# A graph layer: feed-forward by sorted token slots, K and Q with nodes on partitions

## What was changed

- Feed-forward: the shared expert alone is computed for all nodes, in the same five blocks, with its output and the sum x1 as rows (nodes on partitions). The gate's picks are turned into a slot for each node on VectorE and TensorE: eleven blocks of 128 slots, each of one expert only. GpSimd gathers the normalised rows by slot from DRAM, TensorE transposes them and applies the chosen expert (its weights addressed by a register), and the result is added to gathered rows of the sum and scattered to the output. The unchosen expert's constant, relu(b1) @ w2 plus the biases, is computed once for each expert.
- K, Q, the projection up and the layer norm have nodes on partitions and 512 features as columns.
- Sum of K times V: the matrix P = K-transpose times normalised x (scaled by K's norm) is formed, and then multiplied by W_v and summed; V and the transposes of W_v are gone.
- The loops of the edge stage are unrolled, and the feed-forward's weights are loaded at chunk 36 instead of after the chunks.

```diff
+NS = -(-N // 128) + 1
...
+        def kq(i):
+            return i % 8 // 4, 2 * (i // 8) + i % 4 // 2, i % 2
+        EVAC_AT = [1 + 24 * i // 40 for i in range(4 * T)]
+        NORM_AT = EVAC_AT[4 * T - 5] + 1
+        P_AT = [27 + 5 * e // 4 for e in range(KD)]
+        GF_AT = P_AT[KD - 1] + 1
...
-            with sp.Fori(1, KD // 2) as i:
-                for k in range(2):
-                    alone(sp, w_pe, KD + 2 * i + k - 1)
-                    load_w(2 * i + k, W_v, wraw[:, k, :], wv_ld[k])
...
+                if q == P_AT[KD - 1] + 1:
+                    sp.wait_ge(p_pe, 2 * KD)
+                    sp.dma_start(wraw[:, :, :], W_up.rearrange("(k p) d -> p k d", p=128)).then_inc(up_here, 16)
+                    sp.dma_start(sw1s, sw1.rearrange("(k p) h -> p k h", p=128)).then_inc(sw_here, 16)
+                    sp.dma_start(sw2s, sw2.rearrange("(k p) d -> p k d", p=128)).then_inc(sw_here, 16)
+                    for e in range(2):
+                        sp.dma_start(w1s[:, e], w1[e].rearrange("(k p) h -> p k h", p=128)).then_inc(w_here, 16)
+                        sp.dma_start(w2s[:, e], w2[e].rearrange("(k p) d -> p k d", p=128)).then_inc(w_here, 16)
...
+            def rows_of_slot(s):
+                if s >= 3:
+                    pool.wait_ge(sT_pe, 2 * (s - 2))
+                g.indirect_dma_start(xs_s[s % 3], None, x2_d[:, :],
+                                     bass.IndirectOffsetOnAxis(tok_i[:, s:s + 1], 0)).then_inc(xs_got[s % 3], 16)
+            def sums_of_slot(s):
+                if s >= 3:
+                    pool.wait_ge(out_stored, 16 * (s - 2))
+                g.indirect_dma_start(z_s[s % 3], None, z_d[:, :],
+                                     bass.IndirectOffsetOnAxis(tok_i[:, s:s + 1], 0)).then_inc(z_got[s % 3], 16)
+            def store_slot(s):
+                pool.wait_ge(y_dve, 2 * s + 2)
+                if s:
+                    pool.wait_ge(out_stored, 16 * s)
+                g.indirect_dma_start(out[:, :], bass.IndirectOffsetOnAxis(tok_i[:, s:s + 1], 0), z_s[s % 3], None).then_inc(out_stored, 16)
...
+            def take_half(i):
+                kind, t, h = kq(i)
+                to = Qrow[t % 2] if kind else Krow[t]
+                if kind and t >= 2:
+                    act.wait_ge(q_stored[t % 2], 32 * (t // 2))
+                act.wait_ge(kq_pe, i + 1)
+                a.copy(to[:, 512 * h:512 * h + 512], ps[i % 4][0:PR, :])
+                a.activation(ps[i % 4][0:PR, :], ps[i % 4][0:PR, :], ACT.Square,
+                             accum_out=ssq[:, kind, h, t:t + 1]).then_inc(kq_act, 1)
...
+            def scale_x(t):
+                if t in (0, 8):
+                    dve.wait_ge(xs_here[t // 8], 32)
+                mean = mr[:, 0].rearrange("p b k -> p (b k)")[:, t:t + 1]
+                TS(xs[:, t, :], xs[:, t, :], mean, inv[:, 0, t:t + 1], ALU.subtract, ALU.mult).then_inc(xs_dve, 1)
+            def products(e):
+                dve.wait_ge(wv_here[e % 2], 16 * (e // 2 + 1))
+                for h in range(2):
+                    w = Wv_rows[e % 2][:, 512 * h:512 * h + 512]
+                    dve.wait_ge(p_pe, 2 * e + h + 1)
+                    STT(w, ps[(2 * e + h) % 4][:, :], 1.0 / N, w, ALU.mult, ALU.mult,
+                        accum_out=gfh[:, h, e:e + 1]).then_inc(p_dve, 1)
...
-                    TT(KVb[:, e, :], ps[e % 2][:, 0:BR], vb[:, e % 2, :], ALU.mult).then_inc(kv_dve, 1)
-                dve.wait_ge(norm_act, 1 + b + 1)
-                at.link(TS(nrm[:, 0:BR], nrm[:, 0:BR], 1e-12, None, ALU.max))
-                at.link(v.reciprocal(nrm[:, 0:BR], nrm[:, 0:BR]))
-                for e in range(KD):
-                    last = STT(KVb[:, e, :], KVb[:, e, :], 1.0, nrm[:, 0:BR], ALU.mult, ALU.mult, accum_out=gpart[:, e:e + 1])
-                at.link(last)
-                TT(gacc[:, :], gacc[:, :], gpart[:, :], ALU.add).then_inc(block_dve, 1)
...
+            def mix_rows(t):
+                b, k = t // 2, t % 2
+                dve.wait_ge(q_here[k], 32 * (b + 1))
+                at.link(STT(qrow[k], qrow[k], inv[:, 1, t:t + 1], gf_b, ALU.mult, ALU.mult))
+                dve.wait_ge(x_here[b % 2], 64 * (b // 2 + 1))
+                TT(xz[b % 2][:, k], xz[b % 2][:, k], qrow[k], ALU.add).then_inc(xq_dve, 1)
+            def add_up(t):
+                b, k = t // 2, t % 2
+                dve.wait_ge(xq_dve, t + 1)
                 for h in range(2):
+                    half = xz[b % 2][:, k, 512 * h:512 * h + 512]
+                    dve.wait_ge(up_pe, 2 * t + h + 1)
+                    TT(half, half, ps[h][0:PR, :], ALU.add).then_inc(x1_dve, 1)
+            def normalise_x1(t):
+                row_t = xz[t // 2 % 2][:, t % 2]
+                for h in range(2):
+                    dve.wait_ge(x1_dve, 2 * t + h + 1)
+                    at.add(v.bn_stats(lst[:, h, :], row_t[:, 512 * h:512 * h + 512]))
+                at.wait()
+                at.link(v.bn_aggr(lmv[:, :], lst[:, :, :].rearrange("p a s -> p (a s)")))
+                TS(lvr[:, 0:1], lmv[:, 1:2], 1e-5, None, ALU.add).then_inc(var_dve, 1)
+                dve.wait_ge(dev_act, t + 1)
+                at.link(v.reciprocal(lvr[:, 2:3], lvr[:, 1:2]))
+                if t >= 2:
+                    dve.wait_ge(x2_stored[t % 2], 32 * (t // 2))
+                    dve.wait_ge(xT2_pe, 2 * (t - 1))
+                TS(x2row[t % 2], row_t, lmv[:, 0:1], lvr[:, 2:3], ALU.subtract, ALU.mult).then_inc(x2_dve, 1)
+            def score_gate(t):
+                dve.wait_ge(x2_dve, t + 1)
+                STT(qrow[t % 2], x2row[t % 2], 1.0, gate_b[1], ALU.mult, ALU.mult,
+                    accum_out=gate[:, t:t + 1]).then_inc(g_dve, 1)
+            def add_shared(t):
+                b, k = t // 2, t % 2
+                for h in range(2):
+                    half = xz[b % 2][:, k, 512 * h:512 * h + 512]
+                    dve.wait_ge(ys_pe, 2 * t + h + 1)
+                    TT(half, half, ps[6 + h][0:PR, :], ALU.add).then_inc(z_dve, 1)
...
+            def add_routed(s):
+                e = dve.value_load(exp_i[0:1, s:s + 1], min_val=0, max_val=1)
+                if s == 0:
+                    dve.wait_ge(other_act, 4)
+                z = z_s[s % 3]
+                dve.wait_ge(z_got[s % 3], 16 * (s // 3 + 1))
+                at.link(TT(z, z, other[:, bass.ds(e, 1), :].rearrange("p a d -> p (a d)"), ALU.add))
+                for h in range(2):
+                    half = z[:, 512 * h:512 * h + 512]
+                    dve.wait_ge(y_pe, 2 * s + h + 1)
+                    TT(half, half, ps[6 + h][:, :], ALU.add).then_inc(y_dve, 1)
...
-                    for w, to in ((0, ps[k][:, 0:BR]), (1, ps[k][:, BR:2 * BR]), (2, ps[2 + k][:, 0:BR])):
-                        last = chain(to, [(wt[:, w, c, e * 128:e * 128 + 128], XB[:, c, :]) for c in range(KD)])
-                    last.then_inc(kvq_pe, 1)
...
-                        last = mm(ps[4][:, 0:2 * BR], ones[:, :], sq[:, s % 2, :], start=s == 0, stop=s == KD - 1)
...
+            for i in range(4 * T):
+                kind, t, h = kq(i)
+                b, k = t // 2, t % 2
+                if i % 8 == 0:
+                    pe.wait_ge(xb_here[b % 2], 16 * (b // 2 + 1))
+                if i >= 4:
+                    pe.wait_ge(kq_act, i - 3)
+                chain(ps[i % 4][0:PR, :], [(XB[b % 2][:, c, PR * k:PR * k + PR], wt[:, kind, c, 512 * h:512 * h + 512])
+                                           for c in range(KD)]).then_inc(kq_pe, 1)
+            for i in range(2 * KD):
+                e, h = i // 2, i % 2
+                pe.wait_ge(kq_act, 4 * T - 3 + i) if i < 4 else pe.wait_ge(p_dve, i - 3)
+                for t in range(T):
+                    if e == 0 and h == 0:
+                        if t == 0:
+                            pe.wait_ge(kq_act, 4 * T)
+                        pe.wait_ge(xs_dve, t + 1)
+                    last = mm(ps[i % 4][:, :], Krow[t][:, e * 128:e * 128 + 128], xs[:, t, 512 * h:512 * h + 512],
+                              start=t == 0, stop=t == T - 1)
+                last.then_inc(p_pe, 1)
...
-                mm(to[:, 0:PR], xrow[:, 0, cut], ident[0:PR, 0:PR], start=True, stop=False)
-                mm(to[:, PR:BR], xrow[:, 1, cut], ident[0:PR, 0:PR], start=False, stop=False)
-                chain(to[:, 0:BR], [(wraw[:, k, cut], gT[:, k, bass.ds(b * BR, BR)]) for k in range(2)], start=False).then_inc(x1_pe, 1)
...
-            def feed_forward(b, odd, more):
...
-                    chain(ps[j % 2][:, 0:BR], [(w1s[:, x, k, c:c + 128], x2T[odd][:, k]) for k in range(KD)]).then_inc(h_pe, 1)
...
-                    steps = [(w2s[:, j // 4, j % 4, e * 128:e * 128 + 128], hT[:, j]) for j in range(12)]
...
+            def project_up(t):
                 for h in range(2):
+                    if t:
+                        pe.wait_ge(x1_dve, 2 * t - 1 + h)
```

(184 more changed lines are left out.)

704 lines of the change are left out of this document (345 added, 359 removed).

## The computation

```python
xn = layernorm(x)
x = x + gnn(xn, edge_index, ...) + mix(xn)      # gnn ends in out @ W_up, 256 -> 1024
x = x + ffn(layernorm(x))

def mix(x):                                     # W_q, W_k, W_v are 1024 x 1024
    Q = l2norm(x @ W_q.T); K = l2norm(x @ W_k.T); V = x @ W_v.T
    return Q * (sum(K * V, over nodes) / N)

def ffn(xf):                                    # 1024 -> 512 -> 1024, three experts
    top1 = argmax(softmax(xf @ gate_w.T))       # 2 routed experts
    masked = xf[None] * one_hot(top1).T[:, :, None]
    h = relu(masked @ w1 + b1)                  # for both; the unchosen one sees zeros: relu(b1)
    routing = (h @ w2 + b2).sum(over experts)
    return routing + relu(xf @ sw1 + sb1) @ sw2 + sb2
```

## Where the time went without the edit

| what | value |
| --- | --- |
| time, median of 3 runs (range) | 1502.91 us (1501.37 to 1503.65) |
| profiled execution: its own time, its span | 1496.5 us, 1494.5 us |
| mean granted TensorE clock in it | 0.869 |
| busy: TensorE, VectorE, ScalarE, GpSimd | 1148.4, 928.4, 620.6, 495.7 us |
| moved by DMA | 144.59 MB |

### Profiler output for the unedited kernel

How to read it: one execution, slowest core, us unless ns; L and a number is a source line. 1 busy time by engine, 2 the same in 40 slices (tenths; PEclk the granted TensorE clock), 3 DMA queues, 4 the chain that set the end, 5 groups by cost and what they waited for, 6 DMA issues and landing times.

```text
span 1494.5 us, 17968 instructions
## 1 busy us (share of the span) xinstructions
PE 1148.4 (77%) x5021; PEld 955.5 (64%) x5022; DVE 928.4 (62%) x1121; ACT 620.6 (42%) x2183; POOL 495.7 (33%) x525
## 2 busy tenths in 40 slices
PE   2659466849876875976878038649999989999997
PEld 2548355738755764864766013238889878898886
DVE  3536189999999999999999924463422323333101
ACT  2113267786777677677676525300101001011000
POOL 3270377775765767567564000000000000000000
PEclk9879788889997997998899555569999999999998
DMA  6696544453444445345443574110100001000000
GB/s 188 118 145 206 166 133 115 118 152 111 107 117 138 107 107 164 92 107 134 119 109 76 180 252 170 48 69 1 59 29 28 32 29 58 7 22 0 28 0 28
DMA packets 83479, 144.59 MB, mean 97 GB/s; under 512 B 35517, under 2 KB 52861, under 8 KB 82136
## 3 DMA queue, kind: packets, MB, share of 16 engines
q1 hardware_dynamic: 59256, 81.25, 17.8%
q0 software_dynamic: 24160, 62.60, 17.3%
HBM read 119.06 MB, written 24.74 MB: 96 GB/s over the span
## 4 chain that ended last, share of the span: by engine, by line
PE 37%; DVE 31%; issue 16%; DMA 6%; POOL 3%; SPq 3%; ACT 1%; ACTq 1%; DVEq 1%; POOLq 0%
PE ps L1102 32%; DVE arena L842 7%; DVE sc L843 7%; DVE arena L841 7%; POOL arena L485 2%; PE ps L1235 2%; DMA arena<-in_L_mix_W_q_dram 2%; DVE blk L877 1%; DMA arena<-in_L_mix_W_k_dram 1%; DVE blk L882 1%; DMA arena<-in_x_dram 1%; DMA f_d<-arena 1%; DMA xnT_d<-WT 1%; ACTq L631 1%; ACT vb L633 1%
## 5 line engine op out<-in xcount | busy, mean ns | idle before, releaser
L1102 PE MATMUL ps<-blk,WT 128*128 128x250 f32 x3264 | 736.4, 387 | 100.8 <-DVE blk L877 97.6
L1102 PEld LDWEIGHTS ps<-blk,WT 128*128 128x128 f32 x3264 | 639.9, 197 | 209.2 <-issue 130.1
L485 POOL DMA_INDIRECT arena<-xl_tab,TAB x420 | 398.1, 948 | 127.9 <-issue 127.9
L588 ACT ACTIVATE arena<-arena,sc 128x64 f32<-128x64 f32 x1680 | 405.6, 333 | 1.4
L859 DVE TENSOR_REDUCE oo<-arena 128x256 f32<-128x2560 f32 x42 | 199.2, 4744 | 1.5 <-issue 0.7
L1102 PE MATMUL ps<-arena,WT 128*128 128x250 f32 x576 | 130.3, 384 | 3.6 <-issue 3.6
L1102 PEld LDWEIGHTS ps<-arena,WT 128*128 128x128 f32 x576 | 112.6, 196 | 17.9 <-issue 4.0
L841 DVE TENSOR_TENSOR arena<-arena,ps 128x2560 f32<-128x2560 f32 x42 | 118.1, 2811 | 2.4 <-issue 2.2
L842 DVE SCALAR_TENSOR_TENSOR arena<-arena,ps 128x2560 f32<-128x2560 f32 x42 | 118.5, 2821 | 1.4
L843 DVE TENSOR_REDUCE sc<-arena 128x40 f32<-128x2560 f32 x42 | 118.4, 2820 | 1.4
L1064 DVE SCALAR_TENSOR_TENSOR arena<-ps,b2s,arena 128x250 f32<-128x250 f32 x40 | 19.1, 478 | 148.1 <-PE ps L1102 148.1
(11 more groups left out here) (242 smaller groups left out, 940.9 us busy)
## 6 DMA issues: line engine op xcount, KB each, us to landing
arena<-in_x_dram SPq DMA_DIRECT2D x10, 1000.0 KB
WT<-in_L_ffn_w_dram SPq DMA_DIRECT2D x4, 2048.0 KB, 17.4
arena<-xl_tab,TAB POOLq DMA_INDIRECT x420, 2.8
q_d<-blk SPq DMA_DIRECT2D x5, 1125.0 KB, 6.4
arena<-q_d SPq DMA_DIRECT2D x5, 1125.0 KB, 5.1
o_d<-oo SPq DMA_DIRECT2D x42, 128.0 KB, 1.7
xnT_d<-WT SPq DMA_DIRECT2D x5, 1000.0 KB, 11.0
blk<-xnT_d SPq DMA_DIRECT2D x5, 1000.0 KB, 6.8
```

What stands on the lines that cost most here:

```text
L485: g.indirect_dma_start(XL[:, r, j, :], None, xl_tab[:, :], bass.IndirectOffsetOnAxis(TAB[:, q, j:j + 1], 0)).then_inc(xl_here[r], 16)
L588: last = a.mul(m, m, sc[:, r, j, h:h + 1])
L1102: last = mm(out_ap, l, r, start=start and n == 0, stop=stop and n == len(pairs) - 1)
```

## A guess before measuring

The prediction took TensorE to bound the feed-forward and VectorE the edge stage. From 1503 us it took 80 (feed-forward), 17 (edge stage) and 3 (W_v transposes), giving about 1403 us, range 1368 to 1448.

## Measured

Run time went down by 8.6%.

The changed kernel takes 1372.89 us (median of 4 runs, 1371.67 to 1379.95) against 1502.81 us of the kernel before (median of 4 runs): a ratio of 0.9142, 95% interval 0.9113 to 0.9171, or 130 us less. The forecast was 1403 us with a range of 1368 to 1448. The profiled execution of the changed kernel has a span of 1378.2 us (the others had 1369.4 to 1371.9), so the two traces differ by 116.3 us. The profiled execution before was 6 us faster than its median and the one after 7 us slower; that is the rest of the 130 us.

A forecast was written before the change was run, and what follows sets the result against it.

The forecast's parts named there:

- TensorE's work: Feed-forward: fewer products, the identity products gone and about 130 more transposes take some 115 us of work off TensorE.
- 35 us given back for new waits: Feed-forward: layer-norm start, per-block waits on x and z, first gather and last scatter return 35 us, leaving net -80 us.
- The edge chunks: Edge stage: near 45 us of K times V work leaves VectorE, about 28 us comes back, net -17 us.
- the work brought back: Edge stage, VectorE: scaling x and sixteen products with W_v add about 28 us.
- W_v's transposes: Before the edge chunks: dropping these transposes may start the edges a little sooner, counted as -3 us.
- The strongest way to end slower: Edge chunks: TensorE at half clock under K-transpose-times-x stalls VectorE, for about 1600 us; chance of slower overall 0.06.

## Looking back

### Why the prediction was right, and where its terms were off

**Direction and size.** A gain of 100 us was forecast, 130 us were measured, inside the stated range. The main cause is that TensorE, which sets the pace of the feed-forward in both kernels, has 108.3 us less to do there (484.2 us busy before, 375.9 us after), because the chosen expert alone is computed for slots of sorted tokens. The direct proof: with the slot blocks' products formed twice (22 passes of 128 slots, where both experts for all tokens would need 20), the kernel took 1526.0 us, 153 us more. Two passes less would be about 1498 us, an estimate, level with the kernel before. The wide layout by itself makes a column of product at most 2% cheaper than in the kernel before and would not have paid.

That the total came out this near is in part luck. By the two traces the feed-forward gave 32 us more than forecast and the edge chunks 23 us less, and the two errors offset each other.

**TensorE's work, forecast 115 us less, measured 108 us less.** The method was right: price a product by the trace of the kernel before (0.44 us for 250 columns), scale by columns and count products. Slot blocks: 158 us forecast, 154.9 measured; shared expert: 142 and 145.4; constants: 18 and 18.9 with their bias products.

**The step that failed: 35 us given back for new waits.** This is the mis-sized term. It counted waits that the new feed-forward would have (a start, the reload of x, a last scatter), and not those that the old one had. The new ones came near the figure: TensorE idles 30.8 us in the feed-forward after, 9.9 us of it in the start and 14.1 us behind its last product. But it had idled 34.9 us before, 18.6 us of it waiting ahead of sums over partitions and 10.7 us behind its last product. Nothing was to be given back, and the stage gained 112.5 us, not 80. The waits on the reload of x were there, 8 us for each of three blocks, but on VectorE, which has slack: TensorE waited about 1 us for each, and with x reloaded sooner, tile by tile, the time went from 1348.2 to 1346.2 us, which is not clear of noise.

**The edge chunks, forecast 17 us less, measured 6 us more in the two traces.** That VectorE sets this stage was right: without the product of K and x and all that belongs to it the kernel took 1343.0 us, 30 us less, which is VectorE's share and one wait, although some 150 us of TensorE work left. VectorE's own work fell by 20.1 us (634.8 to 614.7 us); the work brought back was put at 28 us, and its main parts, the scaling of x and the products with W_v, measured 19.3 us. The sum left out two things of VectorE's idle time. First, the short gaps between its instructions fell from 23.8 to 10.5 us; the edge loops are unrolled now, but no run undid that alone. Second, and larger, the change brings 39.5 us of long waits. Two of them are on transfers that stand too late: 11.7 us for x, asked for one chunk ahead of its use while it took about 30 us to come, and 17.5 us for a store of chunk sums that stood behind 13 MB of weights on SyncE's queue. The other two are 5.2 us each, for a gather at the start and for ScalarE at the last chunk. With the weights loaded after the chunks and x scaled one chunk later the stage took 637.4 us against 658.6 us before: 21 us less. That this is near the 17 us of the forecast is chance: 20 us less work and 13 us less in gaps, against 12 us of waits that are left.

**W_v's transposes, forecast 3 us less.** With them put back the kernel took 1379.1 us, 6 us more: ScalarE's copies of W_v stood ahead of the copy that VectorE needs for its first score. In profiles whose start is the same program the first score began anywhere from 175 to 182 us, so the size is known to a few us only.

**The strongest way to end slower** was half clock on TensorE in the chunks, with VectorE waiting for the product of K and x. It did not happen: the granted clock was 0.83 from 340 to 600 us (0.89 before), and VectorE never waited for that product. But the margin is small: with the product of K and x formed twice the kernel took 1488.6 us, VectorE waiting 114.7 us, so only about 28 us of 143 us added were hidden. A forecast of a moderately slower TensorE should have counted nearly all of it beyond those 28 us.

**What beats both kernels:** weights loaded after the chunks, x scaled one chunk later and x reloaded tile by tile: 1346.2 us, a ratio of 0.8968 (0.8952 to 0.8984) to the kernel before. Without the reload by tile it is 1348.2 us, and the two intervals overlap.

**What stays open:** why 4 MB of x took about 30 us to land beside the gathers; whether the gathers or its split into 112 and 13 partitions sets that was not tried. The new layout of K and Q and the unrolled loops were not undone by themselves, so their shares in the chunk stage are not known.

### What to carry to other kernels

Price a stage by the work of the engine that is busy through it, and before giving back for new waits, count the idle time that the engine already has in the old version: only the difference moves the time. A large prefetch belongs behind the small stores on the same queue that another engine waits for, or on another queue, and a load must be asked for by its measured landing time ahead of its use, not by one step of the loop. Leaving out masked work pays nearly in full where products set the pace, and doubling those products shows cheaply whether they do.

### What the runs showed of the hardware

- SyncE was held up to 11.0 us at the issue of one 2 MB load when several stood on its queue; GpSimd's issues of the same loads took 0.8 to 1.0 us each. With the loads on GpSimd's queue SyncE was still held 10.7 and 11.7 us at two stores of its own while the weights moved (2.1 and 5.2 us with the weights loaded later).
- A 128 KB store landed 16.7 us after its issue behind 13 MB of loads on the same queue, and 6.2 us after it, twice, with the loads on another queue; the median of such stores was 2.2 us.
- A product of 512 columns in float32 took 0.88 us in the slot blocks at clock 1.00, by column 1.7 ns, which is about four cycles at 2.4 GHz. The Trainium skill, "FP8 and Floating Point Precision", section "TensorE Precision Notes", has four passes for true float32. The 1.7 ns agree with that.
- With TensorE nearly idle its granted clock was 0.50 (600 to 770 us, without the product of K and x). In the joining of the sums it was 0.50 in the traces before and after, although TensorE came from its products up to 833 us before and had idled from 766 us on after; that stage took 122 to 127 us in all versions but one (134.0 us with weights moving beside it).
